# A conv and attention block with a key search behind it, one Trainium2 core: five steps of its tick schedule put elsewhere

## The chip, the cores and the metric

The kernel runs on one core of a Trainium2 chip. The metric is the device time of one execution in microseconds (us). A core has five instruction queues that matter here, each worked off in order: PE (TensorE, matrix products), DVE (VectorE), ACT (ScalarE), POOL (GpSimd) and SP (SyncE, which issues the transfers). An engine that waits for a semaphore stops everything behind it in its queue.

## The reference, cut to what matters

Eight images of 128 channels and 32 x 32 pixels go through one block, in float32:

```python
x = x + conv_block(layernorm_over_channels(x))
t = tokens(x)                                  # 1024 per image, 128 wide
t = t + search(layernorm(t))
...
# conv_block
t = silu(bn(conv1x1(x)));  ys = [t[:64], t[64:]]
for i in range(2):                             # two layers
    z = silu(bn(conv3x3(ys[-1])))
    q, k, v = conv1x1(z)                       # 4 heads of 16
    a = softmax(q @ (k + r) / 4)               # 1024 x 1024 per head
    z = silu(bn(conv1x1(a @ v)))
    ys.append(ys[-1] + z)
out = silu(bn(conv1x1(concat(ys))))
# search: 8 heads
sx, sy = top16(q0 @ keys0), top16(q1 @ keys1)  # of 64 keys each
scores = top16(sx[:, None] + sy[None, :])
h = softmax(scores) * gelu(x @ down[idx])
out = h @ up[idx]
```

## The kernel before, in words

**Ticks.** The program is one software pipeline. Every engine runs the same loop over ticks `g` (L1354 for PE, L1104 for DVE, L818 for ACT, L646 for POOL, L441 for SP); an image starts 64 ticks after the one before it (`T_IMG`), and in each tick every engine does the small steps that tables at L267 to L293 assign to the image's own tick `o = g - 64 i`. Several images are in work at once, the older one first. There is no other order: which tick a step stands in sets its place in the queue, and semaphores do the rest. Since the pattern repeats with each image, ticks can be counted modulo 64.

**The steady work of a tick.** For a row block and a head, PE multiplies `Qs` by the key difference `Kd` (L1206) and by the first half of the keys (L1212); ACT takes the positive part of the former into `above` (L749); DVE adds both and takes the row maximum (L1023, `mx`). Twenty ticks later PE forms the scores again with the maxima subtracted (L1235, two products per tick, three PSUM banks in turn), ACT takes their exponentials into `P` (L741), and in every even tick PE multiplies these by the values (L1246, `weigh`). L1235 waits for `mx` of the tick before in even ticks, and for `P`.

**The chain of a layer (one PSUM bank, CH).** Conv of 3 x 3 in six ticks (`chain`, L1271): three products of 64 rows, then three of 128, each for two column halves of the array (`part`); in the first tick a product of the bias (L1288) opens each half. Then q and k (L1298, ticks `QK_END - 1` and `QK_END`), whose result F is split into three bfloat16 parts: ACT copies the first part (L770), POOL takes the residual (L605), ACT the second part (L774), POOL the third (L613). The difference of the two key halves is made from the same F: POOL L584 (`difference`), ACT L780 (first), POOL L618 (residual), ACT L784 (second), POOL L625 (third). SP writes the parts to memory (`part_out`, `difference_out`) and loads them back in another layout (`stack_in`, `difference_in`).

**After attention.** In `PROJECT` ticks PE turns the weighted sum, DVE takes reciprocals (L1033), POOL spreads them (L591, `recs`), PE turns these (L1263), and a last product gives the new y, which POOL adds (L559, L565); the next layer's conv waits for it.

**Close, and open.** `CLOSE` makes the block's output in PE (L1313 to L1315, from `T_res`, `y_res` and `y_last`), ACT its tanh (L801), DVE the rest (L1068, L1072); `mean` and `var` are the layer norm (DVE's L1075 centres). `OPEN` is the first layer norm of an image (mean, var, norm) and the first 1 x 1 conv, whose result T DVE writes at L1101. Each step of the CH bank waits for the reader of the step before (`ch_before`).

**The key search.** An image's 1024 tokens are eight tiles, each begun 8 ticks after the last (`FFN_START`, `TILE_TICKS`); a step's number is the tile's own tick. PE makes the similarities in two halves (L1176, `SIMS` -4 and -2), ACT copies them (L702, `EVACUATE` -3 and -1), DVE finds the 16 best (L939, L948, L954; ticks 0 to 3), POOL adds the pairs that can win (L511 `shf`, L520 `cand`; tick 4), DVE finds their 16 best (L963, L972, L979 in ticks 5 to 7, L988 `select` in tick 12). ACT then takes three exponentials in tick 13 (`weight_exps`, L712 `e_top`, L715 `e_all` and `e_rest`), POOL subtracts (L528, tick 14), DVE sums (L996, L998, tick 15), POOL weights (L534 to L543, tick 16). `FFN_START` is even, so a tile's odd ticks are the pipeline's odd ticks. Once per image ACT also does the Gelu (L720, tick 46 modulo 64), which needs another function table than the exponentials.

## Time and profile before

| | |
|---|---|
| median of 3 runs | 1802.36 us (1797.09 to 1808.52) |
| the profiled execution, own time | 1809.12 us |
| its span, first to last instruction | 1807.3 us |
| mean granted TensorE clock | 0.885 |
| PE busy | 1519.1 us (84%) |
| DVE busy | 1295.0 us (72%) |
| ACT busy | 1136.3 us (63%) |
| POOL busy | 636.7 us (35%) |

The profile is of one execution. Busy time is the union of an engine's instructions; a wait is the idle time in front of an instruction, put down to what released it last. Matmuls are pipelined and their ends are modelled. The 1.8 us between span and time lie around the program.

### The profile page before, as it was taken

How to read it: one execution, taken by the hardware profiler on the slowest of the kernel's cores; microseconds unless marked ns; L12 is line 12 of the kernel's file. 1: busy time of each engine (PE TensorE's matmuls, PEld its weight loads, DVE VectorE, ACT ScalarE, POOL GpSimd, SP SyncE). 2: the span in 40 equal slices, each digit the busy share in tenths (PEclk: the TensorE clock that was granted, in tenths of full speed). 3: DMA queues.
4: the chain of work that ended last, by engine and by line, in shares of the span. 5: the costliest groups of instructions: out<-in, count | busy, mean ns of one | idle time of the engine just before them, and what ended most of it. 6: DMA issues, size and time to landing. Idle time of an engine off the chain costs nothing. (4 is left out here: it accounts for less than half of the span.)

```text
span 1807.3 us, 29870 instructions
## 1 busy us (share of the span) xinstructions
PE 1519.1 (84%) x6366; PEld 496.1 (27%) x6366; DVE 1295.0 (72%) x8682; ACT 1136.3 (63%) x2203; POOL 636.7 (35%) x1189
## 2 busy tenths in 40 slices
PE   6698899999998998999899988998989887878432
PEld 2321232233223332332223232332223222222110
DVE  3340243247788888887888887888888977888886
ACT  1265267676777777776877687768777864366221
POOL 4102112021435334532443344334243344333433
PEclk9578679899999999999999999999999998579655
DMA  2400440403040404030413041302221013000000
GB/s 65 78 19 24 79 65 22 87 23 62 22 88 29 63 16 99 29 62 8 81 55 45 25 82 50 49 25 48 56 45 28 4 51 49 6 25 7 7 1 12
DMA packets 50474, 76.41 MB, mean 42 GB/s; under 512 B 12565, under 2 KB 22393, under 8 KB 50297
## 3 DMA queue, kind: packets, MB, share of 16 engines
q1 hardware_dynamic: 48152, 74.50, 20.3%
q8 instruction: 55, 0.90, 0.2%
q14 instruction: 123, 1.00, 0.2%
q10 hardware_dynamic: 2144, 0.01, 0.1%
HBM read 45.64 MB, written 24.12 MB: 39 GB/s over the span
## 5 line engine op out<-in xcount | busy, mean ns | idle before, releaser
L741 ACT ACTIVATE P<-PS 128x512 f32<-128x512 f32 x1024 | 556.6, 602 | 65.4 <-PE PS L1235 62.5
L1023 DVE CUSTOM_DVE_ANT_0 above<-PS,above 128x512 f32<-128x512 f32 x512 | 355.0, 693 | 303.9 <-ACT above L749 290.7
L749 ACT ACTIVATE above<-PS 128x512 f32<-128x512 f32 x512 | 307.7, 601 | 282.5 <-PE PS L1206 278.8
L1235 PE MATMUL PS<-Qs,Ks 98*128 98x512 bf16 x1024 | 320.4, 393 | 54.5 <-DVE mx L1023 36.4
L1246 PE MATMUL PS<-P,vt 128*32 128x512 f32 x2048 | 290.1, 640 | 2.9 <-ACT P L741 2.7
L1206 PE MATMUL PS<-Kd,Qs 96*128 96x512 bf16 x512 | 214.1, 418 | 42.2 <-ACT above L749 31.0
L1212 PE MATMUL PS<-Ks,Qs 96*128 96x512 bf16 x512 | 211.4, 413 | 25.5 <-ACT P L741 21.4
L1176 PE MATMUL PS<-sim_w,TC 128*128 128x512 f32 x256 | 162.1, 719 | 68.1 <-ACT sim L702 67.6
L948 DVE MATCH_REPLACE8 simr<-srt,sim 128x64 f32<-128x64 f32 x1024 | 201.9, 227 | 0.0
L1235 PEld LDWEIGHTS PS<-Qs,Ks 98*128 98x128 bf16 x1024 | 90.7, 99 | 228.7 <-issue 82.9
L511 POOL TENSOR_TENSOR shf<-srt 128x256 f32<-128x256 f32 x64 | 39.2, 613 | 316.7 <-DVE srt L954 316.7
L1206 PEld LDWEIGHTS PS<-Kd,Qs 96*128 96x128 bf16 x512 | 51.8, 101 | 310.7 <-issue 177.8
L954 DVE MAX8 srt<-simr 128x8 f32<-128x64 f32 x1024 | 136.7, 229 | 0.4
L939 DVE MAX8 srt<-sim 128x8 f32<-128x64 f32 x1024 | 135.9, 217 | 0.7 <-ACT sim L702 0.7
L520 POOL TENSOR_TENSOR cand<-shf 128x64 f32<-128x64 f32 (+5 forms) x448 | 115.1, 294 | 5.0
L948 DVE MATCH_VALUE_LOAD simr<-srt,sim 128x8 f32 x1024 | 100.1, 98 | 0.0
L988 DVE MATCH_REPLACE8 candr<-top,candr 128x50 f32<-128x50 f32 x512 | 94.6, 223 | 0.0
L972 DVE MATCH_REPLACE8 candr<-top,cand 128x50 f32<-128x50 f32 x512 | 92.8, 195 | 0.0
L534 POOL TENSOR_TENSOR wts<-wts,rden 128x400 f32<-128x400 f32 x64 | 54.7, 855 | 98.2 <-DVE rden L998 97.5
L702 ACT ACTIVATE sim<-PS 128x512 f32<-128x512 f32 x128 | 76.9, 601 | 17.3 <-PE PS L1176 17.3
L528 POOL TENSOR_TENSOR wts<-e_all,e_rest 128x400 f32<-128x400 f32 x64 | 66.0, 1031 | 53.8 <-ACT e_rest L715 53.8
L1176 PEld LDWEIGHTS PS<-sim_w,TC 128*128 128x128 f32 x256 | 43.4, 210 | 148.7 <-issue 148.3
(173 smaller groups left out, 2081.5 us busy)
## 6 DMA issues: line engine op xcount, KB each, us to landing
part_scratch<-parts SPq DMA_DIRECT2D x48, 256.0 KB, 2.0
Qs<-part_scratch SPq DMA_DIRECT2D x96, 128.0 KB, 5.0
Ks<-part_scratch SPq DMA_DIRECT2D x96, 128.0 KB, 6.0
Kd<-difference_scratch SPq DMA_DIRECT2D x96, 64.0 KB, 7.9
Y<-Y SPq DMA_DIRECT2D x32, 136.0 KB, 2.4
X<-in_x SPq DMA_DIRECT2D x16, 256.0 KB, 7.3
t_scratch<-F SPq DMA_DIRECT2D x8, 512.0 KB, 3.2
T_res<-t_scratch SPq DMA_DIRECT2D x8, 512.0 KB, 3.8
```

Source lines behind the costliest of these rows:

```text
L520: last = pool.tensor_tensor(to, a, b2, ALU.add)
L741: act.activation(P[:, done % 2, h, :], PS[:, SECOND if h % 2 else TURN[1 - part], :], ACT.Exp, scale=float(HD) ** -0.5).then_inc(p_ready, 1)
L749: act.activation(above[pair % 2][:, :], PS[:, DIF, :], ACT.Relu).then_inc(above_ready, 1)
L939: last = dve.max(srt[:, t % 2, r, 0:8], sim[:, t % 2, r, :])
L948: last = dve.match_replace(simr[:, r, :], srt[:, t % 2, r, 0:8], sim[:, t % 2, r, :], LOW)
L954: last = dve.max(srt[:, t % 2, r, 8:16], simr[:, r, :])
L1023: dve.tensor_tensor_reduce(out=above[pair % 2][:, :], in0=PS[:, TURN[n % 2], :], in1=above[pair % 2][:, :], scale=1.0, scalar=LEAST, op0=A ...
L1176: pe.matmul(PS[:, FFN, :], TC[i % 2][:, 128 * t:128 * t + 128], sim_w[:, half * HALF:(half + 1) * HALF], start=True, stop=True).then_inc(s ...
L1206: pe.matmul(PS[:, DIF, :], Qs[l][0:SPLIT_ROWS, h, q0:q0 + 128], Kd[l][:, h, :], start=True, stop=True).then_inc(md_ready, 1)
L1212: pe.matmul(PS[:, TURN[n % 2], :], Qs[l][0:SPLIT_ROWS, h, q0:q0 + 128], Ks[l][0:SPLIT_ROWS, h, 0:HALF], start=True, stop=True).then_inc(ma ...
L1235: pe.matmul(PS[:, SECOND if n % 2 else TURN[1 - n // 2 % 2], :], Ks[l][:, h, 128 * c:128 * c + 128], half_of(Qs[l][:, h, :], half), start= ...
L1246: last = pe.matmul(PS[32 * h:32 * h + 32, PV, :], vt[l][:, c, h, :], P[:, done % 2, h, :], start=(c == 0), stop=(c == TILES - 1))
```

## The change

1. The five steps of the key difference start two ticks later (`QK_END + 4` to `+ 6` in place of `+ 2` to `+ 4` on POOL, one behind on ACT), and their three transfers one tick later on SP.
2. `weight_exps` becomes three functions: `e_all` in the tile's tick 8, `e_top` in tick 10, `e_rest` in tick 13. The semaphore `e_ready`, which counted two, becomes `ea_ready` and `er_ready`, and each waiter waits for the one that it needs.
3. The two bias products of a conv stand ahead of its first products, and no longer one in front of each half.
4. Close is made in two ticks: the products with `cv2_a` and `cv2_b` one tick earlier, the one with `cv2_c`, which needs the newest y, where all three stood.
5. The similarities and their copies stand one tick earlier (`SIMS` -5 and -3, `EVACUATE` -4 and -2), so that the products fall in odd ticks. The norm steps of open and the variance steps of close stand one tick later.

```diff
-        OPEN = {-55: ("mean", 0), -54: ("mean", 1), -52: ("var", 0), -45: ("norm", 0), -44: ("norm", 1),
+        OPEN = {-55: ("mean", 0), -54: ("mean", 1), -52: ("var", 0), -44: ("norm", 0), -43: ("norm", 1),
...
-        CLOSE = {142: ("close", 0), 144: ("mean", 0), 146: ("var", 0),
-                 158: ("close", 1), 160: ("mean", 1), 162: ("var", 1)}
+        CLOSE = {141: ("early", 0), 142: ("close", 0), 144: ("mean", 0), 147: ("var", 0),
+                 157: ("early", 1), 158: ("close", 1), 160: ("mean", 1), 163: ("var", 1)}
...
-        SIMS, EVACUATE = {-4: 0, -2: 1}, {-3: 0, -1: 1}
+        SIMS, EVACUATE = {-5: 0, -3: 1}, {-4: 0, -2: 1}
...
-        TOP_C, REPLACE_C, NEXT_C, SELECT, EXPS, SUBTRACT, SUM, WEIGHTS, PRODUCT = 5, 6, 7, 12, 13, 14, 15, 16, 17
+        TOP_C, REPLACE_C, NEXT_C, EXPS_ALL, EXPS_TOP, SELECT, EXPS_REST, SUBTRACT, SUM, WEIGHTS, PRODUCT = 5, 6, 7, 8, 10, 12, 13, 14, 15, 16, 17
...
-                        if 5 <= o - QK_END[l] < 8:
-                            difference_out(l, i, o - QK_END[l] - 5)
+                        if 6 <= o - QK_END[l] < 9:
+                            difference_out(l, i, o - QK_END[l] - 6)
...
-                        if o == QK_END[l] + 2:
+                        if o == QK_END[l] + 4:
                             difference(k)
-                        if o == QK_END[l] + 3:
+                        if o == QK_END[l] + 5:
                             difference_residual(k)
-                        if o == QK_END[l] + 4:
+                        if o == QK_END[l] + 6:
                             difference_third(k)
...
-            def weight_exps(i, t):
+            def exps_of_all(i, t):
                 tt = TILES * i + t
-                act.wait_ge(sel_ready, tt + 1)
+                act.wait_ge(cand_ready, tt + 1)
                 act.wait_ge(rstd2_ready, 2 * i + t // 4 + 1)
                 if tt >= 1:
                     act.wait_ge(w_ready, tt)
+                act.activation(e_all[:, :, :], cand[:, tt % 2, :, :], ACT.Exp,
+                               scale=rstd2[i % 2][:, t:t + 1]).then_inc(ea_ready, 1)
+
+            def exps_of_top(i, t):
+                tt = TILES * i + t
+                act.wait_ge(c16_ready, tt + 1)
+                if tt >= 1:
                     act.wait_ge(den_done, tt)
                 act.activation(e_top[:, :, :, :], top8[:, tt % 2, :, :, :], ACT.Exp,
                                scale=rstd2[i % 2][:, t:t + 1]).then_inc(et_ready, 1)
-                for to, of in ((e_all, cand[:, tt % 2, :, :]), (e_rest, candr2[:, :, :])):
-                    act.activation(to[:, :, :], of, ACT.Exp, scale=rstd2[i % 2][:, t:t + 1]).then_inc(e_ready, 1)
+
+            def exps_of_rest(i, t):
+                tt = TILES * i + t
+                act.wait_ge(sel_ready, tt + 1)
+                act.activation(e_rest[:, :, :], candr2[:, :, :], ACT.Exp,
+                               scale=rstd2[i % 2][:, t:t + 1]).then_inc(er_ready, 1)
...
-                        if o == QK_END[l] + 3:
+                        if o == QK_END[l] + 5:
                             difference_first(k)
-                        if o == QK_END[l] + 4:
+                        if o == QK_END[l] + 6:
                             difference_second(k)
...
+                    if t == 0:
+                        for part in range(2):
+                            pe.matmul(PS[HC * part:HC * part + HC, CH, :], conv_bias[:, l, :], ones3[:, :],
+                                      start=True, stop=False)
                     for part in range(2):
                         to = PS[HC * part:HC * part + HC, CH, :]
                         window = slice(16 * part + dy, 16 * part + dy + 16)
-                        if t == 0:
-                            pe.matmul(to, conv_bias[:, l, :], ones3[:, :], start=True, stop=False)
...
             def close(i, step, half, g):
-                pe.wait_ge(*ch_before(g))
-                if step == "close":
+                if step != "close":
+                    pe.wait_ge(*ch_before(g))
+                if step == "early":
                     if half == 0:
                         pe.wait_ge(res_in, 32 * (i + 1))
                         pe.wait_ge(y_kept, i + 1)
-                    pe.wait_ge(y_ready, 2 * RANK[1, i] + half + 1)
                     pe.matmul(PS[:, CH, :], cv2_a[:, :], half_of(T_res, half), start=True, stop=False)
                     pe.matmul(PS[:, CH, :], cv2_b[:, :], half_of(y_res, half), start=False, stop=False)
+                elif step == "close":
+                    pe.wait_ge(y_ready, 2 * RANK[1, i] + half + 1)
                     pe.matmul(PS[:, CH, :], cv2_c[:, :], half_of(y_last, half), start=False, stop=True).then_inc(fin_ready, 1)
```

## Rows read from the trace of the kernel before

**Rows 1.** The page: busy tenths of PE and DVE in 40 slices of the span.

```profile
PE 6698899999998998999899988998989887878432
DVE  3340243247788888887888887888888977888886
```

**Rows 2.** Windows: length, then busy us of PE, PEld, DVE, ACT, POOL, clock, DMA.

```profile
722.60:910.80 188.20, 172.50 (x788) 56.97 (x786) 157.68 (x1077) 140.24 (x276) 77.16 (x147) 0.97 0.24 50
...
1466.00:1697.00 231.00, 174.32 (x608) 55.95 (x606) 190.57 (x1503) 119.63 (x231) 89.70 (x187) 0.77 0.10 22
1697.00:1808.00 111.00, 35.33 (x66) 13.83 (x66) 86.02 (x769) 22.80 (x43) 44.27 (x99) 0.55 0.02 8
```

**Rows 3.** Waits of PE in one period, 722.6 to 910.8: total us, times, longest.

```profile
PE PS L1235 <- DVE mx L1023: 4.5, 9, 1.0
PE PS L1206 <- ACT above L749: 2.8, 3, 2.3
PE PS L1212 <- ACT P L741: 2.7, 8, 1.4
PE PS L1263 <- POOL recs L591: 2.3, 2, 2.1
PE PS L1288 <- POOL Y L559: 1.2, 1, 1.2
PE PS L1176 <- ACT sim L702: 1.0, 2, 0.6
```

**Rows 4.** The largest wait of DVE in the same period.

```profile
DVE above L1023 <- ACT above L749: 25.5, 25, 2.1
```

**Rows 5.** Timeline of POOL, ticks 7 and 8: start, us, line, operands, count.

```profile
935.67 1.15 POOL L613 TENSOR_TENSOR parts<-R,parts 128x512 bf16<-128x512 f32 x1
936.78 1.26 POOL L584 TENSOR_TENSOR Fd<-F 128x512 f32<-128x512 f32 x1
937.98 0.61 POOL L591 COPY recs<-rec 128x512 f32<-128x512 f32 x1
```

**Rows 6.** Timeline of POOL, tick 50.

```profile
875.32 0.62 POOL L511 TENSOR_TENSOR shf<-srt 128x256 f32<-128x256 f32 x1 [2.21 <-DVE srt L954]
876.02 1.79 POOL L520 TENSOR_TENSOR cand<-shf 128x128 f32<-128x128 f32 x7
```

**Rows 7.** Timeline of DVE, ticks 51 and 52.

```profile
877.19 0.69 DVE L1023 CUSTOM_DVE_ANT_0 above<-PS,above 128x512 f32<-128x512 f32 x1
...
877.85 0.99 DVE L963 MAX8 top<-cand 128x8 f32<-128x50 f32 x8
880.46 0.69 DVE L1023 CUSTOM_DVE_ANT_0 above<-PS,above 128x512 f32<-128x512 f32 x1 [1.62 <-ACT above L749]
```

**Rows 8.** Timeline of ACT, tick 50.

```profile
874.52 1.04 ACT L741 ACTIVATE P<-PS 128x512 f32<-128x512 f32 x2
```

**Rows 9.** Timeline of ACT, ticks 46 and 47.

```profile
862.98 1.28 ACT L720 ACT_TABLE_LOAD   x1
864.27 0.54 ACT L720 ACTIVATE hs<-hs 128x400 f32<-128x400 f32 x1
864.71 0.61 ACT L774 ACTIVATE parts<-R 128x512 bf16<-128x512 f32 x1
865.23 0.58 ACT L749 ACTIVATE above<-PS 128x512 f32<-128x512 f32 x1
865.83 1.28 ACT L741 ACT_TABLE_LOAD   x1
```

**Rows 10.** Timeline of PE: one half of a tile's similarities, in tick 50.

```profile
875.07 1.12 PE L1176 MATMUL PS<-sim_w,TC 128*128 128x512 f32 x2
```

**Rows 11.** Timeline of PE: a conv's first tick and its second.

```profile
903.24 0.37 PE L1288 MATMUL PS<-ones,conv_bias 3*64 3x512 bf16 x1 [1.21 <-POOL Y L559]
...
904.87 1.07 PE L1290 MATMUL PS<-Y,conv_rest 64*64 64x512 f32 x2
...
907.84 1.07 PE L1290 MATMUL PS<-Y,conv_rest 64*64 64x512 f32 x4
```

**Rows 12.** The largest wait of DVE, 1466 to 1697.

```profile
DVE th L1068 <- ACT th L801: 12.8, 4, 4.3
```

**Rows 13.** The chain that ended last, in order of time: behind the last selection.

```profile
1794.65 0.61 ACT e_all L715
```

More of the change, by code:

```diff
@@ L185, in build @@
         var2_ready veps2_ready rstd2_ready h_ready hs_ready g_ready sim_ready sim_in top_ready rep_ready
-        s1_done shf_ready cand_ready et_ready c8_ready c8_rep c16_ready sel_ready e_ready w_ready den_done rden_ready
+        s1_done shf_ready cand_ready et_ready c8_ready c8_rep c16_ready sel_ready ea_ready er_ready w_ready den_done rden_ready
         wn_ready w4_ready w2_ready ws_ready a_ready at_ready at_in up_ready o_ready stored""".split()
@@ L196, in build @@
          h_ready, hs_ready, g_ready, sim_ready, sim_in, top_ready, rep_ready, s1_done, shf_ready, cand_ready,
-         et_ready, c8_ready, c8_rep, c16_ready, sel_ready, e_ready, w_ready, den_done, rden_ready, wn_ready, w4_ready,
+         et_ready, c8_ready, c8_rep, c16_ready, sel_ready, ea_ready, er_ready, w_ready, den_done, rden_ready, wn_ready, w4_ready,
          w2_ready, ws_ready, a_ready, at_ready, at_in, up_ready, o_ready, stored) = (S[n] for n in names)
@@ L304, in tiles @@
             return [(t, o - FFN_START - TILE_TICKS * t) for t in range(TILES)
-                    if -4 <= o - FFN_START - TILE_TICKS * t <= PRODUCT]
+                    if -5 <= o - FFN_START - TILE_TICKS * t <= PRODUCT]
         def attend_at(o):
@@ L330, in build @@
                           [(T_IMG * i + o, name + ("2" if name != "close" else ""), half, i, None) for i in range(B)
-                           for o, (name, half) in CLOSE.items()])
+                           for o, (name, half) in CLOSE.items() if name != "early"])
         gen_steps = sorted([(T_IMG * i + START[l] + o, "rows", half, i, l) for l, i in ATT for o, half in ROWS.items()] +
@@ L514, in candidates @@
                 if tt >= 2:
-                    pool.wait_ge(e_ready, 2 * (tt - 1))
+                    pool.wait_ge(ea_ready, tt - 1)
                 for i0, rows, n in RUNS:
@@ L524, in subtract_rest @@
                 tt = TILES * i + t
-                pool.wait_ge(e_ready, 2 * (tt + 1))
+                pool.wait_ge(ea_ready, tt + 1)
+                pool.wait_ge(er_ready, tt + 1)
                 if tt >= 1:
@@ L640, in close @@
                     if i > 1:
-                        pool.wait_ge(e_ready, 2 * TILES * (i - 1))
+                        pool.wait_ge(er_ready, TILES * (i - 1))
                         pool.wait_ge(hs_ready, i - 1)
@@ L866, in _ @@
                             evacuate_sim(i, t, EVACUATE[x_])
-                        if x_ == EXPS:
-                            weight_exps(i, t)
+                        if x_ == EXPS_ALL:
+                            exps_of_all(i, t)
+                        if x_ == EXPS_TOP:
+                            exps_of_top(i, t)
+                        if x_ == EXPS_REST:
+                            exps_of_rest(i, t)
         @block.vector
@@ L985, in select @@
                 if tt >= 1:
-                    dve.wait_ge(e_ready, 2 * tt)
+                    dve.wait_ge(er_ready, tt)
                 for h in range(FH):
```

## The prediction

> **What bounds the kernel now.** I read four views in this order: the busy digits of the page, the table by windows, the waits of each engine over one image period, and timelines around the largest waits.
>
> The digits show three stages [rows 1]: to about slice 9 TensorE works with a light VectorE, from there to about slice 32 both are at 8 to 9 tenths, and behind that TensorE falls off while VectorE stays at 8. A slice is 45.2 us, so the middle stage is some 1,060 us. One image period in it (64 ticks, so 2.94 us for a tick) takes 188.2 us, with PE busy for 172.5, DVE for 157.7 and ACT for 140.2 [rows 2]; the stage holds 5.6 periods, and I reckon with 5.75 since its ends are alike. PE is nearest to its limit, but 15.7 us of each period are its own waits. The waits say which [rows 3]: VectorE's row maxima (4.5 us in nine pieces), the spread reciprocals L591 of GpSimd (2.3), ScalarE's `above` and `P` (2.8 and 2.7), the new y of GpSimd (1.2), ScalarE's `sim` (1.0). DVE idles more, nearly all of it for `above` [rows 4]: 25.5 us in 25 pieces, because ScalarE is late after a tick with three exponentials and a `sim` copy. That idle time is also a cushion: a DVE that gets its input later by less than a piece costs nothing.
>
> Ticks below are counted modulo 64, found by counting the executions of a line in its loop. The sum is made against the profiled execution's 1809.1 us, which is 0.4% above the median of 1802.4; I scale by that at the end.
>
> **The difference two ticks later.** In tick 7 GpSimd does L613 (1.15 us), then the difference L584 (1.26), and only then, for tick 8, the spread L591, which ends at 938.60 [rows 5]; PE waits 2.1 us of the 2.3 for exactly this [rows 3]. With L584 in tick 9 the spread ends 1.26 us earlier; the `sim` copy of tick 5, also gone from ScalarE's queue, brings L605 and L613 forward by about 0.5. So 1.7 of the 2.1 us go. What was late behind it, ScalarE's first part (it had waited for L584, so that DVE's next `above` came late), goes too: I take 0.7 us of the small row-maximum waits near it. Per period -2.4; in the middle stage -14.
>
> What it costs: the steps land in GpSimd's ticks 9 to 11 (second layer) and 48 to 50 (first layer). L625 of tick 50 waits for ScalarE's second part, which stands behind two `P` exponentials, and now the seven-piece `cand` stands behind L625. Today `shf` starts at 875.32 and `cand` ends at 877.81 [rows 6], just as DVE takes it at 877.85 [rows 7]. In the new order: the two exponentials of tick 50, which end at 875.56 [rows 8], come some 0.6 later, behind the first part (a 512-column copy, 0.6); the second part ends at 876.8, L625 (as L613) at 878.0, `shf` and `cand` (2.5 together) at 880.5. DVE's row maximum (877.19 today [rows 7]) comes later by the same 0.6 and ends about 878.5, so L963 waits some 2.0 us. The 1.62 us of idle before the next row maximum [rows 7] absorb this only where ScalarE stays as late as now; it will not. By the same count the layer-1 case (L618 in tick 10 ahead of `cand`) is late by 1.1, inside an idle piece of 2 us. From below the collision costs nothing, from above twice L613's 1.15 plus 1.79 for each layer, some 4 us a layer. I take +1.4 us for PE in tick 54 and nothing in tick 12. The three transfers to memory leave SyncE one tick later, behind the maxima rows as before; their users start nine ticks on, 26 us, against about 10 us of transfers in all: nothing.
>
> **The large ScalarE wait of tick 48 stays.** PE's 2.29 and 1.39 us there (most of the `above` and a part of the `P` waits) look like the difference's doing, but the timeline says otherwise [rows 9]: ScalarE loads the Gelu table (1.28 us) in tick 46 and the Exp table (1.28) in tick 47, and works without a pause. The change takes L780 (about 0.6) and a `sim` copy out of this stretch and puts `exps_of_all` in, into tick 46. So the `P` exponentials of tick 47, which set the end of PE's wait, come at the same time. I take 0. One thing worsens: the Exp table is now wanted in tick 46, before L749 of tick 47 (today at 865.23, ahead of the load), so `above` comes 1.5 us later and two waits become one. On this the Trainium skill ("ScalarE: Activation LUTs", Rules for kernel authors) says to group calls by table set and to budget about 2.7 us for a switch. Here a load takes 1.28 us, and the Gelu starts 0.01 us behind it [rows 9], so 1.3 is what counts. By the page's figure `above` would come some 2.8 us later than today, 1.3 more than by the row, and with DVE that much later in six periods the sum would be about 7 us higher.
>
> **The exponentials in three ticks, `sim` in odd ticks.** No instruction is added or removed; e_all and e_top leave tick 3 of each eight, the `sim` copies go to even ticks, where the exponentials are not. ScalarE is no longer 1.6 us late every eighth tick, so about 1.6 us of DVE's idle pieces go eight times a period. Below, that is worth nothing by itself (idle DVE is not the bound); above, it is all of the 4.5 us of row-maximum waits. Between them: PE's waits for `sim` go (1.0), of the wait for the new y, whose row maximum in tick 60 is one of those pieces, I take 0.6 of 1.2 away; but DVE is then busy without a break from tick 14 to 22, where a close step and a row maximum follow each other, so most row-maximum waits stay; I take -0.3 for them. A product of 512 columns (1.12 us [rows 10]) moves from a heavy tick to a light one; the sum in PE is unchanged. The first product of an image now follows DVE's centring by less than a tick: PE waits 0 to 0.7 us (one DVE operation of L1023's length), I take 0.5.
>
> **Bias products together.** At the start of a conv the order is bias, two conv products, bias, two conv products: 903.24 to 905.94, 2.7 us, while the next conv tick does four such conv products in 1.07 [rows 11]; the pairs of the two column halves run beside each other there. With both biases ahead this should be about 0.3 to 0.4 plus 1.07: -1.25 us, from 0 (nothing overlaps) to -1.5. PE has no wait in tick 36 and the conv of tick 61 starts when the new y is there, so both count: 16 convs, -20 us over the whole kernel (the first ones too, where PE is alone on the path).
>
> **Close in two steps.** While PE is the bound the two early products only change places, and DVE's row maximum of that tick comes later by as much as its wait for tanh goes: 0. The second early step waits for the T of its own tick, 0 to 0.7, I take 0.5. Behind the middle stage, though, PE has time to spare: DVE waits there 12.8 us in four pieces for the tanh of close [rows 12]. I take back 8 of these and 3 more from ScalarE waits; from 0 to 20. The variance step and the two norm steps, one tick later each, issue the same products; their results are wanted ten ticks and five ticks on: 0.
>
> **End.** Behind the last selection stand e_top, e_all and e_rest before GpSimd can subtract; e_all starts at 1794.65 and takes 0.61 [rows 13]. Only e_rest is left: -0.9. The eight tiles before it are DVE's own work (86.0 of 111 us [rows 2]) and stay.
>
> **The sum.** Difference -14, its last and largest cases outside the stage -2; per period the collision +1.4 and the two new waits +1.0 against `sim` -1.0, y -0.6 and row maxima -0.3, so +0.5, +3 in all; bias -20; late stage -11; end -0.9: -45 us of 1809.1, 2.5%. On the median of 1802.4 that is 1758. A measurement here tells about 1% from no change.
>
> **Rivals.**
> 1. *DVE's cushion is worth much more.* If all row-maximum waits go with the ScalarE lateness, PE loses only the 4 us of tick 48: 15.7 less 4, plus 2.5 of bias, plus about 2 of the 5.6 us that a granted clock of 0.97 [rows 2] takes from 188.2: -16 a period, -92, with the 17 us outside the stage (4.5 convs, late stage, end) 1700, on the median 1693. For it: 25.5 us of idle. Against it: DVE at 157.7 of then 172 us, in one queue with many partners.
> 2. *Slower: GpSimd's `cand` becomes the bound.* Its place is L625 and L618 in front of `cand`, twice a period; it decides once `cand` is later than DVE's next idle piece (1.6 and 2 us). At 4.5 us late in both layers, 9 less 3.7 of cushion leaves 5.3, the two new PE waits add 1.1, and if two more long stops a period take the granted clock from 0.97 to about 0.94 (an estimate), 5 us more: 11.4 against gains of 4.9, +6.5 a period, +37, less 17 outside the stage: 1829, on the median 1822. For it: three engines in turn in two ticks. Against it: my count gives 2.0 and 1.1.
> 3. *No change:* the bias pairs do not overlap and the spread's wait returns as a row-maximum wait a few ticks on, since DVE is at 84%: only the late stage and the end remain, -12, on the median 1790.
>
> **Chances.** Forecast 0.60, rival 1 0.15, rival 2 0.11, rival 3 0.14. So faster by over 1% 0.75, within 1% 0.14, slower by over 1% 0.11. The range reaches from part of rival 1 to just past rival 3: 1712 to 1806; the forecast's own bounds (bias 0 to 24, late stage 0 to 20, collision 0 to 4 a layer) give 1732 to 1790.
>
> **What would show it.** Right: L591's wait under 1 us in tick 9; L1288 twice at the same time and conv start 1.4 us; e_all behind the second table load with PE's single wait of 3.5 to 4 us in tick 48; a new wait of DVE's L963 for `cand` of about 2 us; image periods of about 183 us; L1068's 12.8 us mostly gone. Wrong: `cand` waits of 4 us or a period still at 188 (rivals 2, 3), or row-maximum waits under 1 us a period (rival 1).

## The result, and the profile after

The changed kernel took 1714.55 us (median of 4 runs, 1707.56 to 1721.00) beside 1799.72 (1791.37 to 1808.52) of the kernel before: a ratio of 0.9525 with a 95% interval of 0.9456 to 0.9595. Two more sets, both on one chip, gave 0.9507 [0.9462, 0.9551] and 0.9540 [0.9484, 0.9595]. It gained 85 us, where 45 were forecast.

The page of the changed kernel, for [rows 1]:

```profile
PE   5688899999999999999899989998989897778731
...
DVE  4341243348888988898789889988799888999996
...
PEclk9579679999999999999899999999799999779555
```

VectorE's last slices stand at 9 tenths, where they stood at 8. To compare stages I cut each trace at the ticks of PE in which they change: up to tick 144, 144 to 512 (the middle stage), 512 to 608 (late), and the rest. Windows of the kernel before (length, then busy us of PE, PEld, DVE, ACT, POOL, granted clock, DMA):

```profile
0.00:397.80 397.80, 334.94 (x1263) 107.59 (x1263) 129.92 (x351) 197.33 (x372) 83.02 (x95) 0.81 0.26 52
397.80:1466.10 1068.30, 974.57 (x4432) 318.80 (x4433) 888.55 (x6064) 796.68 (x1560) 419.76 (x809) 0.97 0.23 47
1466.10:1692.80 226.70, 172.18 (x606) 55.41 (x604) 186.27 (x1466) 118.97 (x229) 89.63 (x187) 0.78 0.10 22
```

and of the changed kernel, the last row being the image period that answers to the first of [rows 2] (ticks 256 to 320 in both):

```profile
0.00:367.10 367.10, 305.94 (x1262) 102.63 (x1262) 130.37 (x351) 197.14 (x372) 83.02 (x95) 0.86 0.28 57
367.10:1392.80 1025.70, 947.25 (x4433) 316.61 (x4433) 888.96 (x6064) 797.93 (x1561) 419.87 (x809) 0.96 0.25 48
1392.80:1595.90 203.10, 157.07 (x607) 52.86 (x605) 184.79 (x1467) 119.92 (x230) 89.66 (x187) 0.84 0.12 25
1595.90:1705.70 109.80, 39.62 (x68) 15.22 (x68) 89.80 (x805) 23.34 (x41) 44.05 (x99) 0.50 0.02 8
679.35:860.95 181.60, 168.73 (x788) 56.58 (x786) 157.93 (x1077) 140.47 (x276) 77.13 (x147) 0.96 0.26 51
```

The period fell from 188.2 to 181.6 us (183 forecast). Single executions scatter in the granted clock (ratios leave out those over 1.5% longer than the fastest of their kernel, one of n3's four and three of n2's), so here are all the profiles there are of the two kernels (c2, c1 and c3 below are these kernels again), with the terms of the forecast sorted by stage:

| stage, us | before, two profiles | changed, three profiles | measured, mean | forecast |
|---|---|---|---|---|
| to tick 144 | 397.8, 383.3 | 367.1, 375.4, 373.9 | -18 | -8 (5 convs, 2 of the difference) |
| middle | 1068.3, 1070.9 | 1025.7, 1026.7, 1025.2 | -44 | -25 (-14, +3, 11 convs) |
| late | 226.7, 223.2 | 203.1, 204.5, 203.0 | -21 | -11 |
| end | 114.5, 114.4 | 109.8, 109.9, 109.9 | -4.6 | -0.9 |

Every stage gained about double or more, so it is not one wait that was misread. The waits of PE and DVE in that period of the changed kernel, for [rows 3] and [rows 4]:

```profile
PE PS L1222 <- ACT above L761: 5.8, 4, 3.8
PE PS L1251 <- DVE mx L1039: 3.0, 8, 1.3
PE PS L1279 <- POOL recs L592: 1.0, 2, 0.8
PE PS L1302 <- POOL Y L560: 0.9, 1, 0.9
PE PS L1228 <- ACT P L753: 0.7, 3, 0.3
```

```profile
DVE above L1039 <- ACT above L761: 18.3, 28, 3.0
DVE top L979 <- POOL cand L520: 3.3, 2, 1.9
```

L1222, L1228 and L1251 are L1206, L1212 and L1235 of before. The spread's wait fell from 2.3 to 1.0, the `sim` wait is gone, `P` fell from 2.7 to 0.7, and `above` rose from 2.8 to 5.8: the two waits of tick 48 became one of 3.85. DVE has the new wait for `cand`. Timelines of the changed kernel around the steps of the forecast: GpSimd in ticks 8 and 50 (for [rows 5, 6]), ScalarE in ticks 46 and 47 (for [rows 9]), and PE in ticks 47, 48, 52 and at a conv's first tick (for [rows 11]):

```profile
703.49 1.16 POOL L614 TENSOR_TENSOR parts<-R,parts 128x512 bf16<-128x512 f32 x1
704.59 0.61 POOL L592 COPY recs<-rec 128x512 f32<-128x512 f32 x1
705.16 1.27 POOL L585 TENSOR_TENSOR Fd<-F 128x512 f32<-128x512 f32 x1
...
828.47 1.15 POOL L626 TENSOR_TENSOR d_parts<-Fd,d_parts 128x512 bf16<-128x512 f32 x1 [2.68 <-ACT d_parts L796]
829.59 0.61 POOL L511 TENSOR_TENSOR shf<-srt 128x256 f32<-128x256 f32 x1
830.28 1.80 POOL L520 TENSOR_TENSOR cand<-shf 128x128 f32<-128x128 f32 x7
```

```profile
812.36 1.28 ACT L732 ACT_TABLE_LOAD   x1
813.65 0.54 ACT L732 ACTIVATE hs<-hs 128x400 f32<-128x400 f32 x1
814.10 0.61 ACT L786 ACTIVATE parts<-R 128x512 bf16<-128x512 f32 x1
814.73 1.28 ACT L712 ACT_TABLE_LOAD   x1
816.02 0.63 ACT L712 ACTIVATE e_all<-cand,rstd 128x400 f32<-128x400 f32 x1
816.56 0.58 ACT L761 ACTIVATE above<-PS 128x512 f32<-128x512 f32 x1
```

```profile
812.75 0.60 PE L1251 MATMUL PS<-Qs,Ks 98*128 98x512 bf16 x2
817.19 0.61 PE L1222 MATMUL PS<-Kd,Qs 96*128 96x512 bf16 x1 [3.85 <-ACT above L761]
...
818.14 1.06 PE L1251 MATMUL PS<-Qs,Ks 98*128 98x512 bf16 x2
...
829.96 0.38 PE L1222 MATMUL PS<-Kd,Qs 96*128 96x512 bf16 x1
830.17 0.38 PE L1228 MATMUL PS<-Ks,Qs 96*128 96x512 bf16 x1
...
854.66 0.40 PE L1302 MATMUL PS<-ones,conv_bias 3*64 3x512 bf16 x2 [0.85 <-POOL Y L560]
855.00 1.08 PE L1308 MATMUL PS<-Y,conv_rest 64*64 64x512 f32 x4
```

The spread L592 now stands ahead of the difference L585; `cand` stands behind the third part L626; `e_all` stands behind the second table load, and `above`, behind it, is what PE waits for. The conv starts with both biases at once and is through after 1.42 us, not 2.7. Ahead of the stop of 3.85 us the two L1251 took 0.60 us, behind it 1.06: by the trace's clock record PE stands at 1.2 GHz there, the lower of its two levels, for 10.2 us from 816.9 on.

### The profile page after: what moved, and what is told of

It is laid out like the page before. It is cut to its first block, busy times and chain, and to the rows that moved or that the text cites. A ratio compares the mean times of both kernels' runs of the same rounds, so it can differ in the third digit from the quotient of the medians.

```text
span 1705.7 us, 29855 instructions
## 1 busy us (share of the span) xinstructions
PE 1449.9 (85%) x6366; PEld 487.3 (29%) x6366; DVE 1293.9 (76%) x8682; ACT 1138.3 (67%) x2203; POOL 636.6 (37%) x1189
## 4 chain that ended last, share of the span: by engine, by line
PE 34%; DVE 18%; issue 14%; POOL 9%; ACT 7%; DMA 0%; POOLq 0%; DVEq 0%; ACTq 0%
PE PS L1262 6%; PE PS L1251 5%; DVE simr L964 4%; PE PS L1192 4%; PE PS L1222 3%; DVE above L1039 3%; DVE srt L955 3%; POOL cand L520 3%; PE PS L1228 2%; PE PS L1308 2%; ACT P L753 2%; DVE srt L970 2%; PE PS L1310 2%; ACT above L761 2%; DVE candr L988 1%
## 5 line engine op out<-in xcount | busy, mean ns | idle before, releaser
L1039 DVE CUSTOM_DVE_ANT_0 above<-PS,above 128x512 f32<-128x512 f32 x512 | 350.6, 685 | 232.7 <-ACT above L761 227.3
L1251 PE MATMUL PS<-Qs,Ks 98*128 98x512 bf16 x1024 | 318.5, 392 | 37.9 <-DVE mx L1039 24.1
L1262 PE MATMUL PS<-P,vt 128*32 128x512 f32 x2048 | 284.4, 628 | 1.9 <-ACT P L753 1.5
L1222 PE MATMUL PS<-Kd,Qs 96*128 96x512 bf16 x512 | 213.0, 416 | 66.5 <-ACT above L761 56.2
L1228 PE MATMUL PS<-Ks,Qs 96*128 96x512 bf16 x512 | 210.3, 411 | 12.4 <-ACT P L753 8.2
L1251 PEld LDWEIGHTS PS<-Qs,Ks 98*128 98x128 bf16 x1024 | 92.3, 99 | 214.1 <-issue 70.5
L1222 PEld LDWEIGHTS PS<-Kd,Qs 96*128 96x128 bf16 x512 | 51.9, 101 | 350.5 <-issue 207.8
L979 DVE MAX8 top<-cand 128x8 f32<-128x50 f32 x512 | 63.6, 197 | 34.4 <-POOL cand L520 34.4
L964 DVE MATCH_VALUE_LOAD simr<-srt,sim 128x8 f32 x1024 | 82.4, 80 | 0.0
L726 ACT ACTIVATE e_rest<-candr,rstd 128x400 f32<-128x400 f32 x64 | 40.3, 629 | 57.8 <-DVE candr L1004 57.8
```

Of the source, the lines that this page charges most:

```text
L964: last = dve.match_replace(simr[:, r, :], srt[:, t % 2, r, 0:8], sim[:, t % 2, r, :], LOW)
L1039: dve.tensor_tensor_reduce(out=above[pair % 2][:, :], in0=PS[:, TURN[n % 2], :], in1=above[pair % 2][:, :], scale=1.0, scalar=LEAST, op0=A ...
L1222: pe.matmul(PS[:, DIF, :], Qs[l][0:SPLIT_ROWS, h, q0:q0 + 128], Kd[l][:, h, :], start=True, stop=True).then_inc(md_ready, 1)
L1228: pe.matmul(PS[:, TURN[n % 2], :], Qs[l][0:SPLIT_ROWS, h, q0:q0 + 128], Ks[l][0:SPLIT_ROWS, h, 0:HALF], start=True, stop=True).then_inc(ma ...
L1251: pe.matmul(PS[:, SECOND if n % 2 else TURN[1 - n // 2 % 2], :], Ks[l][:, h, 128 * c:128 * c + 128], half_of(Qs[l][:, h, :], half), start= ...
L1262: last = pe.matmul(PS[32 * h:32 * h + 32, PV, :], vt[l][:, c, h, :], P[:, done % 2, h, :], start=(c == 0), stop=(c == TILES - 1))
```

## The experiments

Ratios are to the kernel before on the same chip; where two differ by less than 1%, I go by the waits. Runs in which a part is taken back use the code of before for it.

### The two kernels again

c1 and c3 are the changed kernel, c2 is the kernel before, without an edit.

> The changed kernel itself once more, to see how far its times and its first stage (up to tick 144, 289 us in its first profile against 319 before) scatter from chip to chip. Theory 1 (the changed order itself shortens the stretches at 1.2 GHz, because fewer pieces of PE idle time stand in them): median 1705 to 1722, first stage 285 to 293 us again. Theory 2 (the first profile caught a lucky clock, and the first stage gains only the bias products and the difference): median 1725 to 1745, first stage 300 us or more in its profile.

> The kernel before once more, for a second profile of it: how far its own first stage (319 us up to tick 144, 130 of them at 1.2 GHz) and its late stage (226.7) scatter. Theory 1 (the long stretches at 1.2 GHz belong to the order of before): first stage 313 to 322 us, late stage 224 to 228. Theory 2 (its first profile had an unlucky clock): first stage under 310.

c1: 1719.54 us (1698.83 to 1721.61), ratio 0.9507; ticks 0 to 144 took 298.1 us. c2: 1792.33, ratio 0.9969 [0.9925, 1.0014]; the same ticks took 302.7, the late stage 223.2. So theory 2 holds for the start, though not for c1's median: the 319 of the first profile of before came from its clock (0.81 up to tick 144, 0.84 in c2), and the 289 of the changed kernel likewise (0.86, 0.83 in c1). The middle and the late stage repeat within 4 us. c3 took 1713.65, and the clock falls in tick 47 of all six of its middle periods, for 6.8 to 10.2 us, as expected.

### The bias products

```diff
+                    if t == 0:
+                        for part in range(2):
+                            pe.matmul(PS[HC * part:HC * part + HC, CH, :], conv_bias[:, l, :], ones3[:, :],
+                                      start=True, stop=False)
                     for part in range(2):
...
-                        if t == 0:
-                            pe.matmul(to, conv_bias[:, l, :], ones3[:, :], start=True, stop=False)
```

a1 makes this edit alone on the kernel before, n1 takes it back alone in the changed one.

> The kernel before with the two bias products together and nothing else changed. Theory 1: 40 us or more faster than before, about 1758 (0.977), 25 us or more of it ahead of tick 144, where ticks 32 to 40 take about 16 us. Theory 2: 20 us faster, 1780 (0.989), ahead of tick 144 about 5 us.

> The changed kernel with the two bias products of a conv apart again, one in front of each half; all else as changed. Theory 1 (the bias step was mis-sized: apart from 1.25 us a conv it keeps the granted clock up behind the conv's first tick): the time rises by 40 us or more over the changed kernel, to about 1755 (0.975 of the kernel before), and ticks 32 to 40 of the first stage are back at about 23.5 us with some 13 us at the lower clock (16.1 and none in the changed kernel). Theory 2 (the step is worth its 20 us, and the clock in the first stage follows from the difference or from chance): about 1735 (0.963), ticks 32 to 40 at about 17.5 us.

a1: 1772.63 us, ratio 0.9848 [0.9796, 0.9900], so -27 us with 18 to 37; middle stage 1052.8, ticks 0 to 64 117.8, 64 to 144 181.6. n1: 1735.88, ratio 0.9622 [0.9547, 0.9697], some 20 us above the changed kernel in the median (its profile is of its fastest execution, 1716.09); ticks 0 to 64 113.1, 64 to 144 176.6, as in the changed kernel's first profile, so its quick start doesn't come from the bias. The forecast of 20 stands.

### The difference two ticks later

```diff
-                        if o == QK_END[l] + 2:
+                        if o == QK_END[l] + 4:
                             difference(k)
```

(and the same shift for its other steps and transfers). a2 makes it alone on the kernel before, n2 takes it back in the changed one.

> The kernel before with nothing but the difference two ticks later. Theory 1 (my terms: -2.4 us a period for the spread's wait, +1.4 for cand, and what the first stage's clock gives back): L591's wait of 2.1 us in tick 9 under 0.9, periods 2 to 3 us shorter, first stage 5 to 10 us shorter, in all 15 to 25 us faster than before, ratio 0.986 to 0.991. Rival (cand waits return as row-maximum waits and eat the gain): periods within 1 us of before, ratio above 0.994.

> The changed kernel with the difference steps where they were before (two ticks earlier, transfers one tick earlier). By the prediction's terms: the wait of PE for recs in tick 9 back at 2.1 us or above (0.81 in the changed kernel), the wait of DVE for cand in ticks 11 and 51 gone (1.35 and 1.91), the period 182.0 us up by 1 us, about 1721 (0.956). Rival (the difference carries the middle stage, since ScalarE stops for it as well): the period up by 4 us, 1740 (0.967).

a2: 1798.02 us, ratio 0.9982 [0.9952, 1.0012]: the rival is right by the total. Its mechanism is only a part: in the middle stage the spread's waits fell from 11.6 to 5.6 us and the row-maximum waits rose from 30.4 to 33.7, so PE's idle time fell by 4; but PE was busy for 990 us instead of 975, at a clock of 0.96 instead of 0.97, and the stage took 1080.4 us. n2: three executions took 1733.92 to 1736.16 us and one 1705.32, below the changed kernel's median, so there is no ratio, and n2 doesn't show that the difference is worth anything. In the profile, which is of one of the three, ticks 0 to 144 take 303.8, the middle periods 178.7 to 184.3, the late stage 206.3, the end 109.9. Its middle stage waits 73 us, less than the changed kernel's 78, and is busy for 962 instead of 947 at a clock of 0.95.

### The exponentials and the similarities

Four kernels take these back in the changed one. n3 only puts the three exponentials into tick 13, where `e_all` still waits for `cand` alone; n6 also lets all three wait for the selection, as before; n4 puts the similarities, copies, norm and variance steps back to the old ticks; n7 is n4 and n6 together. a4 makes both edits on the kernel before. In a4, as in n5 below, PE's wait for the newest y also stands behind the first of close's three products instead of ahead of it; in their whole profiles PE waits there for 0.8 and 2.8 us. Of the cut below n3 has the first pair of lines, n6 the first two pairs, n4 the last and n7 all three.

```diff
-        TOP_C, REPLACE_C, NEXT_C, EXPS_ALL, EXPS_TOP, SELECT, EXPS_REST, SUBTRACT, SUM, WEIGHTS, PRODUCT = 5, 6, 7, 8, 10, 12, 13, 14, 15, 16, 17
+        TOP_C, REPLACE_C, NEXT_C, EXPS_ALL, EXPS_TOP, SELECT, EXPS_REST, SUBTRACT, SUM, WEIGHTS, PRODUCT = 5, 6, 7, 13, 13, 12, 13, 14, 15, 16, 17
...
-                act.wait_ge(cand_ready, tt + 1)
+                act.wait_ge(sel_ready, tt + 1)
...
-        SIMS, EVACUATE = {-5: 0, -3: 1}, {-4: 0, -2: 1}
+        SIMS, EVACUATE = {-4: 0, -2: 1}, {-3: 0, -1: 1}
```

> The changed kernel with all three exponentials in a tile's tick 13 again. Theory 1 (my prediction: the exponentials spread over three ticks take ScalarE's lateness away, worth the sim and new-y waits in the middle stage, some ScalarE waits in the late stage and 0.9 us at the end): 5 to 15 us slower than the changed kernel, the end stage 1 us longer, middle period about 1 us longer. Rival (DVE's idle cushion is worth more than I took, and the exponentials were what emptied it): 20 to 40 us slower, each middle period 3 us longer or more, with row-maximum waits of PE back at 4 us a period.

> The changed kernel with the similarities, their copies, norm and var in the ticks of before; exponentials still in three ticks. If the even spread of PE work over odd and even ticks carries the surplus (theory 3: DVE's idle pieces were worth more than I took), the period of 182.0 us rises by 3 us or more and the time to 1735 (0.964) or more. If only the waits for sim count (1.0 us a period), about 1721 (0.956).

> The changed kernel with the three exponentials together again in tick 13, all behind the last selection, and the similarities left in odd ticks. Theory 1 (what counts is that a sim copy and the exponentials do not stand in one tick of ScalarE, and either edit does that): within 8 us of the changed kernel, late stage 203 to 208, only the end 1 us longer. Rival (the exponentials' separate waits carry the gain: e_all need not stand behind the selection): 25 to 40 us slower, 1745 to 1760, late stage 214 or more.

> The changed kernel with the similarities and their copies at the old ticks and the three exponentials together again in tick 13, all behind the last selection: so what is left of the change is bias, difference and close in two steps. With the exponentials alone put back into one tick nothing was lost, with the similarities alone 11 us behind tick 512. Theory 1 (either of the two edits keeps sim copy and exponentials apart in ScalarE, so only both together show their worth): late stage 215 to 222 us, end 113 to 115, middle periods 2 us longer than the changed kernel's, 25 to 35 us slower in all, 1745 to 1755. Rival (the exponentials are worth nothing at all, only the similarities' tick counts): late stage 212 to 215, end 112, periods as in the changed kernel, 8 to 14 us slower.

> The kernel before with the exponentials in three ticks and the similarities in odd ticks, and nothing else. Theory 1 (the pair is worth by itself what its undoing cost, 44 us): 1750 to 1765, ratio 0.970 to 0.980, PE's waits for mx 2 us a period or more below the 4.8 of before, late stage 206 to 211, end 109.9. Rival (the pair pays only where the difference stands two ticks later, because PE then still waits for the spread): ratio 0.984 to 0.992, periods within 2 us of before.

| kernel | median us | ratio | PE idle in the middle, us | late, us | end, us |
|---|---|---|---|---|---|
| changed (c1) | 1719.54 | 0.9507 | 78 | 204.5 | 109.9 |
| n3 | 1714.87 | 0.9473 [0.9420, 0.9526] | 80 | 205.7 | 109.9 |
| n4 | 1722.79 | 0.9554 [0.9492, 0.9616] | 78 | 214.3 | 112.1 |
| n6 | 1734.33 | 0.9615 [0.9559, 0.9671] | 80 | 206.0 | 110.7 |
| n7 | 1763.16 | 0.9787 [0.9744, 0.9829] | 91 | 219.3 | 114.4 |
| a4 | 1778.13 | 0.9852 [0.9815, 0.9888] | 78 | 207.4 | 110.0 |
| before | 1802.21 | 1 | 94 | 226.7 | 114.5 |

The idle time of the middle stage (length less PE's busy time in the windows) falls from 94 (before) or 91 (n7) to 78 (n4) or 80 (n6) by either edit: it is enough that a `sim` copy and the exponentials no longer stand in one tick of ScalarE. Spreading the exponentials over ticks is worth nothing beside that (n3), and the end lost nothing there because `e_all` still runs ahead of the selection. n6's waits are those of its theory 1, its total is not: PE is busy for 966 us at a clock of 0.95. The late stage needs the similarities' new ticks. And 44 us lie between n7 and c1 (50 by the ratios), more than n7's theory 1 allowed, but only 27 between a4 and before, where the ratio is that of a4's rival. The middle stages of a4, by its windows,

```profile
384.60:1459.50 1074.90, 996.50 (x4432) 322.65 (x4433) 890.19 (x6064) 799.63 (x1561) 421.42 (x809) 0.94 0.23 46
```

and of n7 and c1:

```profile
364.90:1421.20 1056.30, 964.90 (x4432) 316.33 (x4432) 888.51 (x6079) 799.67 (x1560) 420.05 (x811) 0.96 0.24 47
...
375.40:1402.10 1026.70, 948.90 (x4433) 315.92 (x4434) 890.64 (x6079) 797.17 (x1561) 420.33 (x811) 0.96 0.24 48
```

a4's idle time is 15 us shorter than before's, and yet its middle stage is no shorter than 1068.3, since PE is busy for 22 us more at a granted clock of 0.94 instead of 0.97. What it gained stands in the late stage and the end. From n7 to c1 the clock is 0.96 in both, and the middle stage shrinks by 30 us: idle time by 14, PE's busy time by 16. This is the likely reason why the parts alone (27 for the bias, 3 for the difference, 27 here, 7 for close by n5 against c1) make 64 us and all together 85; by the intervals of the ratios the 64 is uncertain by some 17 us and the 85 by 12 (estimates), so the totals alone hardly show it.

The waits of PE in the middle stage, first before, then a4, show what the edits took away:

```profile
PE PS L1235 <- DVE mx L1023: 30.4, 65, 1.1
PE PS L1212 <- ACT P L741: 17.3, 49, 1.6
PE PS L1206 <- ACT above L749: 15.6, 18, 2.3
```

```profile
PE PS L1222 <- ACT above L761: 38.5, 33, 3.8
...
PE PS L1251 <- DVE mx L1039: 10.5, 43, 1.1
PE PS L1228 <- ACT P L753: 6.6, 34, 0.4
```

Row-maximum waits lost 20 us, `P` waits 11; `above` took 23 back.

### Close in one tick

```diff
-        CLOSE = {141: ("early", 0), 142: ("close", 0), 144: ("mean", 0), 147: ("var", 0),
-                 157: ("early", 1), 158: ("close", 1), 160: ("mean", 1), 163: ("var", 1)}
+        CLOSE = {142: ("close", 0), 144: ("mean", 0), 147: ("var", 0),
+                 158: ("close", 1), 160: ("mean", 1), 163: ("var", 1)}
```

> The changed kernel with close's three products in one tick again. Theory 1 (my prediction: nothing in the middle stage, 8 of the late stage's 12.8 us of tanh waits): 5 to 10 us slower than the changed kernel, all of it behind tick 512. Rival (the late stage's 23.6 us came from elsewhere: the similarities in odd ticks and the exponentials): within 4 us of the changed kernel, late stage 203 to 206 us.

1723.13 us, ratio 0.9545 [0.9508, 0.9582], too near to c1's 1719.54 to tell; late stage 208.3, some 5 us over the changed kernel's mean. By the stage it is theory 1, at its lower end.

### What is left: `cand` first, and the Gelu later

```diff
                 for i, o in images(g):
+                    for t, x_ in tiles(o):
+                        if x_ == CANDIDATES:
+                            candidates(i, t)
+                for i, o in images(g):
                     for l in range(LAYERS):
```

> The changed kernel with the pair sums (shf, cand) ahead of the chain steps in each of GpSimd's ticks, so that the difference's third part no longer stands in front of them. Theory 1 (the wait of DVE for cand, 1.35 us in tick 11 and 1.91 in tick 51, costs PE about what I took for it, 1.4 us a period, in tick 54): both waits under 0.3, PE's waits in ticks 53 and 54 (2.2 us together) down by 1 to 1.5, 5 to 9 us faster than the changed kernel. Rival (those waits lie inside DVE's idle time, as the trace of before with its 2 us pieces would have it): the same within 3 us.

```diff
-        OUTPUT = {173: ("h", 0), 195: ("at", 0), 197: ("up", 0), 227: ("at", 1), 229: ("up", 1)}
+        OUTPUT = {181: ("h", 0), 195: ("at", 0), 197: ("up", 0), 227: ("at", 1), 229: ("up", 1)}
```

> The changed kernel with the Gelu eight ticks later, in tick 54 (modulo 64). Theory 1 (PE's stop of 3.85 us in tick 48 is the two table loads of 1.28 us, which land in the exponentials and a sim copy of ticks 46 and 47): the stop goes from tick 48 and one of 2 to 4 us appears in ticks 55 to 57; total within 6 us of the changed kernel. Rival (the stop is the q and k chain's work in ScalarE, whatever the loads do): a stop of over 3 us stays in tick 48, and a further one of 2 us or more comes in ticks 55 to 57, 8 to 15 us slower.

> The kernel with the Gelu eight ticks later, once more, beside the changed kernel on one chip. Theory 1 (the stop of tick 48 and the clock behind it are worth 16 us): 1690 to 1705, 12 to 20 us faster than the changed kernel beside it, no stretch at 1.2 GHz behind tick 47 of any middle period. Rival (the first pair of runs stood on different chips): within 8 us of it.

> The changed kernel itself, as the measure for the two beside it: 1708 to 1724 by either theory, stretches of 7 to 10 us at 1.2 GHz behind tick 47 of most middle periods.

> The changed kernel with the pair sums first in GpSimd's tick and the Gelu eight ticks later. If the two left-over waits are independent (v1 took 1.5 us a period of PE's waits in ticks 53 and 54 away, v3 the stretches at 1.2 GHz behind tick 48's stop, 1701 in all): 1688 to 1698, ratio 0.934 to 0.941. Rival (the Gelu and its loads now stand where cand was late, so one cover serves both): the same as with the Gelu alone, 1698 to 1704.

v1: 1709.67 us, ratio 0.9476 [0.9434, 0.9518]. Both `cand` waits of DVE are gone, and PE's waits in ticks 53 and 54 fell from 2.2 us to 0.7, as theory 1 has it; the total lies too close to c1 to tell. In the period of ticks 256 to 320 PE now waits 1.2 us for row maxima (v1), not 3.0:

```profile
PE PS L1253 <- DVE mx L1041: 1.2, 6, 0.3
```

v3: 1700.93, ratio 0.9419 [0.9371, 0.9467], and again 1703.55, ratio 0.9480 [0.9407, 0.9553], beside c3's 1713.65 on one chip. That is 10 us, more than the 6 of theory 1 for v3 and less than the 12 of theory 1 for its repeat, and at the edge of what can be told. In place of the stop of 3.85 us in tick 48 there are now three waits of 1.3 us together, and two of 2.0 together stand in tick 56, so the stop was the Gelu with its table loads. On these the Trainium skill ("ScalarE: Activation LUTs", Rules for kernel authors) has some 2.7 us for every switch; here each load takes 1.28, as before, and the next instruction starts 0.01 to 0.02 behind it. With both edits, v13: 1705.33, ratio 0.9447 [0.9414, 0.9479], no faster than v3 alone, as the rival has it (1.3 us above its range).

What v3 shows above all is the clock, 0.99 in its middle stage (0.98 in the repeat). In the changed kernel's profile a stretch at 1.2 GHz, of 3.4 to 10.2 us, begins in tick 47 of each of the six middle periods; in v3 one of 3.4 us begins in tick 48 of the first and of the last, and none between.

```profile
365.00:1370.90 1005.90, 933.21 (x4433) 312.92 (x4433) 888.84 (x6065) 794.78 (x1561) 419.81 (x809) 0.99 0.25 49
...
846.00:862.43 16.43, 16.43 (x83) 4.71 (x81) 13.77 (x98) 11.29 (x23) 5.59 (x16) 1.00 0.23 71
```

### The difference early, the Gelu later

b1 is v3 with the difference at its old ticks.

> The kernel with the Gelu eight ticks later, and the difference at its old ticks. Theory 1 (by its waits alone the difference's two ticks are worth nothing: the spread's 1.1 us against the 1.5 of cand): within 5 us of the kernel with the Gelu later, periods 176 to 179 us. Rival (the forecast: net 8 us in the middle stage and 2 outside): 8 to 15 us slower than it, periods 179 us or more.

1745.63 us, ratio 0.9704 [0.9634, 0.9775]: 42 us slower than v3 on the same chip, more than either theory. The windows of b1's middle stage and of its ticks 318 to 324, which answer to the two rows of v3 above:

```profile
381.00:1429.20 1048.20, 964.74 (x4432) 321.76 (x4433) 891.03 (x6064) 797.29 (x1561) 420.45 (x809) 0.95 0.23 47
...
876.52:899.30 22.78, 22.78 (x82) 5.41 (x81) 13.86 (x98) 11.50 (x23) 5.61 (x16) 0.70 0.15 51
```

Idle time makes 11 us of the 42 (83.5 against 72.7: the spread's wait of 2.0 in tick 9 is back, and a new one of 1.4 in tick 49 for the negated maxima, which stand behind the early difference in GpSimd's queue); 32 us are PE busy for longer on the same products. The last rows show it plainly: six ticks without any idle time take 22.78 us at a clock of 0.70 and 16.43 at 1.00. The Trainium skill ("TensorE: Matmul & The Clock Gate", Terms) puts the penalty at the throttled time by the share of pulses held back; by this, as an estimate, 0.30 of 22.78 is 6.8 us, and the rows differ by 6.35. By the trace's clock records 95.6 us of b1's middle stage and 27.3 of v3's stood at 1.2 GHz; half of each makes 34 us between them (an estimate), and PE's busy time differs by 32. b1's four executions took 1737.75 to 1748.17; but n2, whose difference stands in the same ticks, took 1705.32 in one of four, so how much of the 42 us comes with every execution is not shown.

## Why the forecast was right about some steps and wrong about the sum

- **Bias, right.** -1.25 us a conv was forecast. In the middle stage L1288 and L1290 together fell from 56.0 to 41.7 us by the table of lines, 1.3 for each of 11 convs; alone it measured -27 us with 18 to 37.
- **The difference: its waits right, its price open.** `cand` waits of 2.0 and 1.1 were forecast, 1.91 and 1.35 came; the spread's wait went to 0.8. Net of the collision I had 8 us in all; a2 measured a gain of 3, with -2 to +9, which leaves the 8 possible. Where the other edits and the later Gelu are in, b1 shows it worth 42, by the clock more than by waits; n2 allows no figure.
- **The failed step: exponentials and similarities.** I gave them -8 in the middle stage (of which -0.3 a period for row maxima), some 3 in the late stage and 0.9 at the end: 12 us. Alone they measured 27 (20 to 33), on top of the rest 44: by the profiles of n7 and c1 30 in the middle stage, 15 in the late one and 4.5 at the end, while c1's start took some 10 longer. Three terms were mis-sized. The middle stage's waits: for row maxima -1.7 over the stage was forecast and -20 measured in a4, 23 of this and of the `P` waits' 11 were given back at `above`, and with the rest PE's idle time fell by 14 to 15, not 8; its busy time, at which I put nothing, fell by 16 from n7 to c1. The late stage: I read only DVE's tanh waits there [rows 12] and passed over PE's own, of which the second largest was

```profile
PE PS L1176 <- ACT sim L702: 13.0, 11, 2.9
```

  before, and gone after: the `sim` copies stood in ScalarE's queue behind exponentials that waited for the selection. This stage fell from 226.7 to 207.4 in a4; 9 of these 19 us are PE's idle time and 10 its busy time, at a clock of 0.82 instead of 0.78, which I had not priced either. The end: e_rest alone behind the last selection gave 0.8 of its 4.6; n4 and n6 place the rest in the similarities' ticks (112.1 with the old ones, 110.7 with the new), probably since `sim` copies no longer stand behind exponentials there either.
- **"The sum in PE is unchanged", wrong.** In a stream of such products each wait of PE costs more than the idle time that the profile shows. In PE's timeline of before, tick 52, a product stands ahead of a wait of 0.19 us:

```profile
877.10 0.39 PE L1206 MATMUL PS<-Kd,Qs 96*128 96x512 bf16 x1
877.68 0.38 PE L1212 MATMUL PS<-Ks,Qs 96*128 96x512 bf16 x1 [0.19 <-ACT P L741]
```

  L1212 starts 0.58 us behind L1206; in the changed kernel (829.96 and 830.17 above) it follows after 0.21. A product runs 0.39 to its own end, but the next one may start 0.22 after it, and a wait loses that overlap. Counted over all records of the middle stage, PE had idle time over 0.02 us ahead of 232 instructions before and of 162 after: 70 by 0.16 is 11 us (an estimate), which stand as less busy time. The Trainium skill has both ends of this ("TensorE: Matmul & The Clock Gate", Single matmul latency and Back-to-back issue gap): by its formulas, as an estimate, a product of 512 columns takes 379 ns alone and 216 in a row, and the trace agrees with 0.38 to 0.39 us and 0.21 to 0.22.
- **The middle stage in terms.** Idle time -15 (forecast -11), bias -14 (-14), 70 waits less -11 (0); these make 40 of the 44. But the clock worked the other way: by the trace's clock records 58.0 us of the stage stood at 1.2 GHz before and 75.1 in the changed kernel, and half of the difference is 9 us more (an estimate). So some 13 us of the shorter busy time stand in none of these terms. Waits shorter than 0.16 us, which the profile shows as busy time alone, may be a part of them; no run here separates it.
- **Close, about right.** 8 us of the late stage forecast, about 5 seen in n5's profile. L1068's 12.8 us of tanh waits are 0.7 now (L1084).
- **The stop of tick 48, right**, 3.5 to 4 forecast and 3.85 measured, its cause shown by v3; that the clock falls behind it was not priced.
- **The start.** -18 measured, -8 forecast; c2 shows that the profiles of one kernel differ by 14 us there, so the rest isn't settled.

Rival 1, that DVE's cushion is worth much more, was the right direction: PE's row-maximum waits did go with ScalarE's lateness in a4. Its size failed, since `above` took most of it back.

What stays open: why the clock falls for 3.4 us behind one stop and for longer behind another with the same waits. From tick 61 or 62 it falls for 13.7 to 17.1 us in four middle periods of a4 and of b1, for 10.2 in one period of the changed kernel's first profile and of c1, and not at all in c3 and v3, and all of them have a wait of about 0.85 us there. The waits alone don't tell it, and no run here does.

## What to carry to other kernels

Price a wait of a pipelined TensorE at its idle time and the lost overlap (0.16 us for products of 512 columns here), count waits as well as summing them, and read the waits of every stage on the bounding engine before a term is given to it. Two edits that each take one of two colliding steps out of a tick do the same work, so measure them together and each undone. Where a granted clock stands between 0.94 and 0.99, a step of no worth by its waits can decide tens of microseconds, and parts measured one at a time need not add up.

## What the hardware showed that was not expected

The same products without any idle time took 22.78 us at a clock of 0.70 and 16.43 at 1.00, in two kernels that differ in where three GpSimd steps and their copies stand; a difference of 0.04 in the granted clock of the middle stage was worth 32 us of busy time.
